# A one-layer language-model tower on one Trainium2 core: every engine's order of work written anew, one elementwise product moved to ScalarE, a shorter start, expert blocks joined earlier to the attention part, and a smaller plan

## The chip, the cores and the metric

The kernel runs on one core of a Trainium2 chip. The metric is the device time of one execution in microseconds, as the median of three runs. The trace is of one further execution. The engines are called here as the profile calls them: PE (TensorE), PEld (its weight loads), DVE (VectorE), ACT (ScalarE), POOL (GpSimd), SP (SyncE, which only issues transfers).

## The reference, cut to what matters

32 sequences of 128 tokens, width 128. An embedding with a keep mask, one causal attention over each sequence (8 query heads, 2 key-value heads, head size 64, latent projections, rotary parts, RMS norms on heads), and 8 expert networks (128 to 512 to 128, exact Gelu) of which each token takes its best two.

```python
h = take(weight * keep / 0.9, words)                     # (32, 128, 128)
h = h + attn(layernorm(h))
#   c_q = rms(x @ W_DQ); q = rms([c_q @ W_UQ, rope(c_q @ W_QR)])
#   c_kv = rms(x @ W_DKV); k = rms([c_kv @ W_UK, rope(x @ W_KR)]); v = c_kv @ W_UV
#   out = (softmax(causal(q k^T / 8)) v + x @ W_VR) @ W_O
h = h + ffn(layernorm(h))
#   n = layernorm(x) * ln_g + ln_b; logits = n @ w_r.T + b_r; best two of 8, gates = softmax
#   ffn = x + sum_k gate_k * (gelu(n @ W1[e_k] + b1[e_k]) @ W2[e_k] + b2[e_k])
```

## The kernel before, in words

**Tiles and stages.** One tile is one sequence: 128 tokens on the partitions. 32 tiles go through an attention pipeline; then 71 blocks of 128 token slots each go through one expert. Nothing is planned by a compiler: each engine has a list of its own, written by hand as a function `step(st, u)` with one `if active(st, AT[name])` for each operation. `AT[name]` is the lag: at step `st` the operation works on tile `st - AT[name]`. Order on an engine is the order of these `if`s; semaphores (one for each operation, counting tiles) tie the engines together.

**The attention pipeline.** POOL gathers each tile's embedding rows and keep values by indirect DMA (`gather`), two for a tile. DVE takes layer-norm statistics (`ln1_stats`, `ln1_mv`, `ln1_x`); all inverse roots of a step are made together: ACT takes a logarithm and an exponential (L785, L787), and DVE does one Newton step in three small operations (`norm_n1`, `norm_n2`, `norm_rs`, L1121 to L1134). DVE writes the normalised row `xn` (L1166); PE turns it, ACT copies it out (`xnT`); PE multiplies it by folded weights (`proj_q` and `proj`, two matmul instructions each: L618, L649); ACT squares (L822 to L831) and copies `v`; DVE sums the squares (`q_squares` L1216, `k_squares` L1221), applies the rotary tables (`rope_b` L1231 and L1232, `rope_a` L1045) and collects the arguments of the norms (`head_x`, L1056 to L1069, six operations each waiting for the last). POOL adds the rotary half (`rope`, L387) and scales the keys (`k_norm`, L393). PE turns queries and keys, ACT copies them (`qT`, `kT` L810), PE makes the scores of all eight heads in one buffer `sc` (L661, L666), DVE takes the row maxima (`row_max`, L1237) and `neg_max` (L1035), ACT the exponentials (L768 and others), POOL divides (`probn`, L400, L408), PE turns the probabilities, ACT copies them (`pT`), PE multiplies by values and by the output weights (`oT_ps`, `attn`), DVE adds the row (`h1`) and takes the second layer norm. Every fourth tile DVE ranks four tiles' tokens by expert (`pick`, `both`, `rank`, `slot`), and POOL writes each token twice, by indirect DMA, to the list of its expert in HBM (`list_rows`).

**The start.** DVE sets ten constants before it casts the word indices; POOL then issues 4 gathers, makes constants, and issues 18 more (`GATHERED = 22`) before its first step; it issues 3 in each later step. SP issues the 4.5 MB of expert weights straight after the small weights. The first tile's rows reach `proj` through lags of up to 5.

**The expert blocks.** A plan (`plan_a` for the first 33 blocks, after 20 tiles; `plan_b` for the other 38, after all 32) computes on DVE which expert and which rows each block has; `plan_b` compares all blocks with all 24 segments in 128x912 operations, over nine blocks. SP loads block `t`, PE turns it (L706), ACT applies gain and bias (L868), DVE copies the expert's first-layer weights (`copy_weights`, L1338, ring of 3), PE makes the hidden layer (L713, 8 matmul records), ACT the Gelu (L877), PE the output (L721, 8 records), DVE adds the bias (`take`, L1354), POOL scatters it (L450, ring of 8). The last attention steps are called between the first blocks. ACT's Gelu needs another table than its exponentials and logarithms; it is first used behind the last logarithm of the last tile. At block 16 DVE begins to finish the residual rows (`finish`), and from block 52 it mixes the two expert rows of a token (`mix`), which SP loads; the last group of tiles is 28 to 31.

## Time and profile before

| | us |
|---|---|
| three runs, median (lowest, highest) | 534.28 (533.87, 534.95) |
| the profiled execution, its own time | 530.82 |
| the profiled execution, its span | 529.0 |
| busy: PE / DVE / ACT / POOL | 409.9 / 408.9 / 366.4 / 306.6 |

The span runs from the first to the last instruction. The tables of the trace give times from the start of the span. A busy sum is a mean over very different stages, so the stages have to be read one by one.

### The profile page before, as it was taken

How to read it: one execution, taken by the hardware profiler on the slowest of the kernel's cores; microseconds unless marked ns; L12 is line 12 of the kernel's file. 1: busy time of each engine (PE TensorE's matmuls, PEld its weight loads, DVE VectorE, ACT ScalarE, POOL GpSimd, SP SyncE). 2: the span in 40 equal slices, each digit the busy share in tenths (PEclk: the TensorE clock that was granted, in tenths of full speed). 3: DMA queues.
4: the chain of work that ended last, by engine and by line, in shares of the span. 5: the costliest groups of instructions: out<-in, count | busy, mean ns of one | idle time of the engine just before them, and what ended most of it. 6: DMA issues, size and time to landing. Idle time of an engine off the chain costs nothing. (4 is left out here: it accounts for less than half of the span.)

```text
span 529.0 us, 12766 instructions
## 1 busy us (share of the span) xinstructions
PE 409.9 (77%) x2854; PEld 299.5 (57%) x2884; DVE 408.9 (77%) x1664; ACT 366.4 (69%) x1362; POOL 306.6 (58%) x344
## 2 busy tenths in 40 slices
PE   3237878787787787788788688856998999999970
PEld 1114544544444444455455355444987999999960
DVE  3445998999999999999999999854784665667753
ACT  0114888788788788788887788864665777777751
POOL 5774665666666656656556456551777754545531
PEclk9968999999999999999999999997999999999996
DMA  5930000000000000000000000200233233244553
GB/s 135 313 74 22 7 17 11 12 11 11 12 11 12 21 26 16 21 23 11 22 12 20 13 11 17 58 16 27 70 79 81 90 93 84 72 137 146 162 170 96
DMA packets 35450, 29.67 MB, mean 56 GB/s; under 512 B 9336, under 2 KB 30656, under 8 KB 35376
## 3 DMA queue, kind: packets, MB, share of 16 engines
q1 hardware_dynamic: 27680, 17.74, 12.7%
q0 software_dynamic: 6368, 11.04, 6.5%
q8 instruction: 27, 0.44, 0.4%
q14 instruction: 47, 0.39, 0.3%
q10 hardware_dynamic: 1328, 0.06, 0.2%
HBM read 16.81 MB, written 12.01 MB: 54 GB/s over the span
## 5 line engine op out<-in xcount | busy, mean ns | idle before, releaser
L450 POOL DMA_INDIRECT slots_y<-ysb,y_idx x71 | 71.0, 1000 | 65.9 <-DVE ysb L1354 59.6
L877 ACT ACTIVATE hid_b<-pj,ws 128x128 f32<-128x128 f32 x284 | 81.0, 368 | 40.4 <-PE pj L713 40.4
L713 PE MATMUL pj<-xsT_b,ws 128*128 128x128 f32 x568 | 78.5, 282 | 6.8 <-issue 5.4
L713 PEld LDWEIGHTS pj<-xsT_b,ws 128*128 128x128 f32 x568 | 70.6, 195 | 9.7 <-issue 7.8
L376 POOL DMA_INDIRECT listed_x<-hn_all,pos_all x64 | 64.9, 1014 | 16.5 <-issue 14.9
L768 ACT ACTIVATE prob<-sc,nmax,norm_w 128x128 f32<-128x128 f32 x128 | 56.9, 462 | 10.3 <-DVE nmax L1035 10.3
L1338 DVE COPY ws<-w1x 128x644 f32 x71 | 36.8, 519 | 34.3 <-DVE ysb L1354 33.4
L610 PE MATMUL pt<-pT_b,vt 128*64 128x512 f32 x128 | 35.1, 620 | 31.2 <-ACT pT_b L852 31.2
L393 POOL TENSOR_TENSOR qh<-qh,norm_w 128x128 f32<-128x128 f32 x32 | 12.8, 401 | 62.6 <-DVE norm_w L1134 62.5
L408 POOL TENSOR_TENSOR probn<-prob,linv 128x512 f32<-128x512 f32 x32 | 33.3, 1040 | 25.5 <-DVE linv L1197 25.4
L846 ACT ACTIVATE pT_b<-pt,norm_w 128x512 f32<-128x512 f32 x32 | 22.0, 687 | 35.5 <-PE pt L675 35.5
L618 PE MATMUL pj<-w_proj,xnT_b 128*128 128x512 f32 x64 | 37.6, 671 | 8.4 <-DVE qh L1045 4.0
L721 PE MATMUL qo<-w,hid_b 128*128 x288 | 39.2, 280 | 5.0 <-ACT hid_b L877 5.0
L1237 DVE TENSOR_REDUCE rmax<-sc 128x8 f32<-128x1024 f32 x32 | 38.7, 1211 | 2.3 <-PE sc L666 2.3
L666 PEld LDWEIGHTS sc<-kT_b,qT_b 64*128 64x128 f32 x512 | 31.4, 189 | 13.9 <-issue 13.9
L721 PEld LDWEIGHTS qo<-w,hid_b 128*128 128x128 f32 x288 | 35.9, 196 | 5.3 <-issue 5.3
L721 PE MATMUL sc<-w,hid_b 128*128 x280 | 37.8, 279 | 0.0
L366 POOL DMA_INDIRECT uval_all<-in_L_tok_mask_u,words_T x32 | 30.6, 957 | 12.4 <-issue 7.0
L636 PE MATMUL pt<-wo,oT_b 128*128 128x136 f32 x256 | 36.2, 285 | 2.0 <-ACT oT_b L776 1.9
L666 PE MATMUL sc<-kT_b,qT_b 64*128 64x128 f32 x512 | 37.5, 286 | 0.1
L387 POOL TENSOR_TENSOR qh<-qh,rope_bb 128x320 f32<-128x320 f32 x32 | 28.1, 879 | 15.3 <-DVE qh L1045 15.0
L868 ACT ACTIVATE xsT_b<-ms,b_col,g_col 128x128 f32<-128x128 f32 x71 | 33.5, 472 | 4.0 <-PE ms L706 3.9
(225 smaller groups left out, 1136.6 us busy)
## 6 DMA issues: line engine op xcount, KB each, us to landing
xs<-listed_x SPq DMA_DIRECT2D x71, 65.0 KB
y<-slots_y SPq DMA_DIRECT2D x32, 128.0 KB, 2.3
w1x<-in_L_ffn_W SPq DMA_DIRECT2D x1, 2048.0 KB, 10.1
out<-res_all SPq DMA_DIRECT2D x32, 64.0 KB
slots_y<-ysb,y_idx POOLq DMA_INDIRECT x71, 2.5
listed_x<-hn_all,pos_all POOLq DMA_INDIRECT x64, 2.3
listed_x<-spare SPq DMA_DIRECT2D x15, 65.0 KB
uval_all<-in_L_tok_mask_u,words_T POOLq DMA_INDIRECT x32, 2.4
```

Source lines behind the costliest of these rows:

```text
L376: pool.indirect_dma_start(listed_x, bass.IndirectOffsetOnAxis(ap=pos[:, k, i:i + 1], axis=0), hn[:, i, :], None).then_inc(s[f"listed{int(i ...
L450: pool.indirect_dma_start(slots_y, bass.IndirectOffsetOnAxis(ap=y_idx[:, n % OR:n % OR + 1], axis=0), ysb[:, n % OR, :], None).then_inc(y_ ...
L610: last = pe.matmul(pt[g * HD:(g + 1) * HD, 0:512], vt[:, b4, g * HD:(g + 1) * HD], pT[:, b, g * 512:(g + 1) * 512], start=True, stop=True)
L618: pe.matmul(pj[:, 0:512], xnT[:, b, :], w_proj[:, 0:512], start=True, stop=True).then_inc(s["proj_q"], 1)
L636: pe.matmul(at, oT[:, b, c, :], wo[:, c, :], start=(c == 0), stop=False)
L666: last = pe.matmul(sc[:, at:at + P], qT[r, b, c, :], kT[r, b, :], start=False, stop=(c == G - 1), skip_group_check=True)
L713: last = pe.matmul(pj[:, b * 512 + c * P:b * 512 + (c + 1) * P], ws[:, n % WR, c * P:(c + 1) * P], xsT[:, b, :], start=True, stop=True)
L721: last = pe.matmul(y_bank(n)[:, 0:P], hid[:, b, c, :], w2[:, bass.ds(e * (FC * P) + c * P, P)], start=(c == 0), stop=(c == FC - 1))
L768: last = act.activation(prob[:, b, h * P:(h + 1) * P], sc[:, h * P:(h + 1) * P], ACT.Exp, bias=nmax[:, b, h:h + 1], scale=norm_w[:, n, RS, ...
L877: last = act.activation(hid[:, b, c, :], pj[:, b * 512 + c * P:b * 512 + (c + 1) * P], ACT.Gelu, bias=ws[:, w, C_B1 + c:C_B1 + c + 1])
L1237: dve.tensor_reduce(rmax[:, b, :], sc[:].rearrange("p (h k) -> p h k", k=P), AX.X, ALU.max, negate=True).then_inc(s["row_max"], 1)
L1338: dve.tensor_copy(ws[:, t % WR:t % WR + 1, :], w1x[:, bass.ds(e, 1), :]).then_inc(s["w1_copy"], 1)
```

## The change: what it does

- **Order and lags.** All `step` functions are written in a new order with new lags (0 to 10 in place of 1 to 15). A tile's squares, norms, key scaling, scores, `row_max` and `neg_max` now belong to one DVE step.
- **Work moved between engines.** The normalised row `xn` is an ACT Identity with scale `krs` and bias `shift`; `shift` is a new DVE operation of one column. The copies `v` and `xnT` go from ACT to DVE. Two dependent operations of `head_x` become one (the k sum takes its epsilon from an extra column of `sqk`). Results of the norms are kept in a table for all tiles (`rs`), so nothing is copied to `ln2`. `pick` and `slot` are one operation each for both choices.
- **The start.** `words_T` is cast right after its transpose; most constants are made later. `GATHERED` is 10, the ring of rows 12, embedding rows go ahead of keep values. Two small weights go to ACT's queue. SP waits for the fourth `row_max` before it issues the expert weights.
- **Joining the stages.** ACT's first Gelu (and its table) stands right behind the last exponentials. The last three tiles' second norms no longer use ACT's logarithm: DVE makes their roots in ten small operations from an integer guess (`late_roots`), during blocks 5 to 7; their logits, ranks and slots follow in blocks 8 to 15.
- **The plan.** `plan_b` puts one block on one partition, sums over 32 segments in small operations, and PE spreads the result by one matmul with a diagonal. It has four stages of tiles (20, 28, 30, 32).
- **The blocks and the end.** Rings: weights 4, outputs 10, slot pairs 10; weights are copied two blocks ahead of use by `take`; `y_idx` goes with `take`; POOL lists one row set for a block. The mixing of tiles 20 to 27 is spread; their loads are issued before the remaining stores. The last tiles are mixed as 28 and 29, then 30 and 31; ACT's queue shares the last loads and stores.

```diff
@@ lags
-    "oT_ps": 7, "proj_q": 4, "qT_ps": 5, "attn": 7, "kT_ps": 5, "proj": 4, "xnT_ps": 3, "scores": 5,
...
+    "xnT_ps": 0, "proj_q": 1, "proj": 1, "qT_ps": 2, "kT_ps": 2, "scores": 3, "pT_half_ps": 4, "pT_ps": 4, "oT_ps": 4,
+    "attn": 4, "rank_ps": 8,
+    "norm_exp": 0, "xn": 1, "squares": 2, "squares_q": 2, "qT": 2, "kT": 3, "exp0": 3, "exp3": 3, "exp6": 3, "pT_half": 4,
...
-GATHERED = 22
-ROWS = 16
+LATE_LN2 = 29
+GATHERED = 10
+ROWS = 12
-YR = 8
-WR = 3
-OR = 8
+YR = 10
+WR = 4
+OR = 10
-    CUTS = (20, 28, NT)
+    CUTS = (20, 28, 30, NT)
@@ POOL, one step
-                if gathered[0] < 2 * NT:
-                    gather(DMAS)
...
+                transfers(st, 1)
...
+                transfers(st, 2)
@@ SP
+            sp.wait_ge(s["row_max"], U)
+            sp.dma_start(w1x[:, :, 0:F], W1.rearrange("e d f -> d e f")).then_inc(s["experts_in"], 16)
@@ ACT
+                if active(st, AT["xn"]):
+                    i, b = st - AT["xn"], (u - AT["xn"]) % U
+                    act.wait_ge(s["shift"], i + 1)
+                    reused(act, "xnT_ps", i, U)
+                    act.activation(xn[:, b, :], res[:, i, :], ACT.Identity, bias=shift[:, b:b + 1],
+                                   scale=krs[:, b:b + 1]).then_inc(s["xn"], 1)
...
+            def at_probs(st):
+                if st == STEPS:
+                    turn_block(1)
+                    gate_exp(slice(0, LATE))
+                    hide(0)
@@ DVE, plan
-                    signal(dve.tensor_tensor(p_cmp[:], iota_b[:].unsqueeze(2).to_broadcast([P, NL, SEG]), wide(p_end[:]), ALU.is_ge))
...
+                    signal(dve.tensor_scalar(p_on[:], p_end[:], iota_p[:, 0:1], None, ALU.is_le))
...
+                    dve.wait_ge(s["plan_ps"], 1)
+                    dve.tensor_copy(block_ef[:, NA:NB], pt[:, NL:2 * NL])
@@ DVE, blocks
+            for t in range(FFN2, STEPS_C):
+                index(t - FFN2)
+                take(t - FFN2)
+                copy_weights(t + WR - FFN2)
```

POOL's new order of one step: k_norm, probn, probn_half, one transfer, rope, two transfers. DVE's: rope_b, kv_x, rope_a, ln2_mv, k_squares, top, q_squares, top_idx, ln2_x, kv_inv, k_x, ln1_stats, keep, q_x, ln1_mv, head_x, ln1_x, pick, both, hn, norm_n1, logit_x, norm_n2, rank, logit_in, norm_rs, keep_rs, inv_half, shift, inv_sum, slot, h1, v, ln2_stats, xnT, slot_f, row_max, logits, neg_max. PE's: scores, pT_half, pT, oT_ps, proj_q, rank, attn, qT_ps, proj, kT_ps, xnT_ps. ACT's: xn, kT, squares, squares_q, pT_half, pT, three exponentials, oT, three exponentials, logarithm and exponential of the norms, two exponentials, qT. `proj` of tile n+1 waits for `logit_x` of tile n, as before.

## Rows read from the trace of the kernel before

**Rows 1.** Windows by stage: length, busy us (instructions) of each engine, PE clock, DMA.
```profile
0.00:45.60 45.60, 17.57 (x56) 9.09 (x57) 17.41 (x85) 6.80 (x26) 31.22 (x47) 0.85 0.58 157
...
191.00:240.00 49.00, 39.08 (x250) 23.56 (x255) 46.56 (x198) 39.22 (x155) 30.24 (x34) 1.00 0.06 20
...
346.60:373.50 26.90, 17.56 (x106) 14.43 (x107) 14.13 (x82) 14.87 (x47) 10.44 (x11) 0.81 0.09 26
373.50:402.00 28.50, 27.08 (x230) 25.63 (x229) 21.61 (x73) 19.73 (x67) 22.10 (x22) 1.00 0.32 81
402.00:440.00 38.00, 34.77 (x305) 34.07 (x304) 21.52 (x74) 26.62 (x89) 24.83 (x26) 1.00 0.29 87
440.00:470.00 30.00, 30.00 (x269) 30.00 (x268) 18.47 (x62) 23.53 (x80) 15.12 (x16) 1.00 0.26 74
...
500.00:517.80 17.80, 13.32 (x110) 12.43 (x109) 11.76 (x46) 10.73 (x33) 7.69 (x8) 1.00 0.55 161
```

**Rows 2.** The tile rmax: durations min/median/max in ns, first and last start.
```profile
L1237 DVE TENSOR_REDUCE rmax<-sc x32: 1205/1209/1225, 45.6 to 346.6; 128x8 f32<-128x1024 f32 x32
```

**Rows 3.** Timeline of the start: start, length, what, idle before it and releaser.
```profile
5.71 1.11 POOL L366 DMA_INDIRECT uval_all<-in_L_tok_mask_u,words_T  x1 [4.16 <-DVE words_T L915]
...
16.21 0.15 DVE L1093 TENSOR_SCALAR keep_all<-uval_all 128x1 f32<-128x1 f32 x1 [5.07 <-DMA res_all<-in_L_tok_weight,words_T]
...
39.30 0.87 POOL L387 TENSOR_TENSOR qh<-qh,rope_bb 128x320 f32<-128x320 f32 x1
...
45.60 1.23 DVE L1237 TENSOR_REDUCE rmax<-sc 128x8 f32<-128x1024 f32 x1 [0.91 <-PE sc L666]
```

**Rows 4.** Timelines of DVE and of POOL in one late attention step.
```profile
203.87 0.17 DVE L1035 TENSOR_TENSOR nmax<-rmax,norm_w 128x8 f32<-128x8 f32 x1
...
205.38 1.45 DVE L1065 SCALAR_TENSOR_TENSOR norm_x<-norm_x,small 128x2 f32<-128x2 f32 x1
...
208.30 0.18 DVE L1134 SCALAR_TENSOR_TENSOR norm_w<-norm_w 128x16 f32<-128x16 f32 x1
...
205.93 0.87 POOL L387 TENSOR_TENSOR qh<-qh,rope_bb 128x320 f32<-128x320 f32 x1
208.62 0.40 POOL L393 TENSOR_TENSOR qh<-qh,norm_w 128x128 f32<-128x128 f32 x1 [1.82 <-DVE norm_w L1134]
```

**Rows 5.** Three DVE lines by source: durations min/median/max in ns.
```profile
L1166 DVE TENSOR_SCALAR xn_b<-res_all,mv,krs x32: 346/1073/1145, 21.9 to 324.9; 128x128 f32<-128x128 f32 x32
L1216 DVE TENSOR_REDUCE ss<-sq x32: 658/662/687, 26.0 to 336.4; 128x8 f32<-128x512 f32 x32
L1231 DVE TENSOR_TENSOR rope_bb<-pj,sin x32: 304/308/325, 27.9 to 337.4; 128x160 f32<-128x160 f32 x32
```

**Rows 6.** Timeline of an early step, from one tile's exponentials to the next's.
```profile
57.34 0.46 ACT L768 ACTIVATE prob<-sc,nmax,norm_w 128x128 f32<-128x128 f32 x1
...
61.33 0.40 POOL L393 TENSOR_TENSOR qh<-qh,norm_w 128x128 f32<-128x128 f32 x1 [1.76 <-DVE norm_w L1134]
...
62.24 0.38 ACT L810 ACTIVATE kT_b<-ms,qk_w 128x128 f32<-128x128 f32 x1
...
63.17 0.13 PEld L661 LDWEIGHTS sc<-causal,ident_b 128*128 128x128 bf16 x2 [0.17 <-issue]
...
66.25 0.17 DVE L1035 TENSOR_TENSOR nmax<-rmax,norm_w 128x8 f32<-128x8 f32 x1
...
66.66 0.46 ACT L768 ACTIVATE prob<-sc,nmax,norm_w 128x128 f32<-128x128 f32 x1
```

**Rows 7.** Timeline of ACT at its first Gelu.
```profile
364.35 1.28 ACT L877 ACT_TABLE_LOAD   x1
...
365.64 1.14 ACT L877 ACTIVATE hid_b<-pj,ws 128x128 f32<-128x128 f32 x4
```

**Rows 8.** Groups by line: one of plan_b's five wide operations.
```profile
L1004 DVE TENSOR_REDUCE block_ef<-p_val 128x38 f32<-128x912 f32 x1 | 1.1, 1104 | 0.0
```

**Rows 9.** Timeline of POOL: the last scatter.
```profile
517.78 0.97 POOL L450 DMA_INDIRECT slots_y<-ysb,y_idx  x1 [0.31 <-DVE ysb L1354]
```

More of the change, by code:

```diff
@@ L55 @@
+    "plan", "plan_diag", "plan_ps", "root", "blocks", "list_ends", "padded", "listed0", "listed1", "gate_exp", "gates",
 )
[L59 removed]
+PREP_SCALED, PREP_LATENT, PREP_ROUTER, PREP_ROWS, PREP_CENTRE, PREP_TURNED, PREP_WOR, PREP_ALL = 3, 5, 9, 13, 15, 17, 18, 19
 AT = {
[L63 to L71 removed]
@@ new lines @@
+    "xnT_ps": 0, "proj_q": 1, "proj": 1, "qT_ps": 2, "kT_ps": 2, "scores": 3, "pT_half_ps": 4, "pT_ps": 4, "oT_ps": 4,
+    "attn": 4, "rank_ps": 8,
+    "norm_exp": 0, "xn": 1, "squares": 2, "squares_q": 2, "qT": 2, "kT": 3, "exp0": 3, "exp3": 3, "exp6": 3, "pT_half": 4,
+    "pT": 4, "oT": 4,
+    "keep": 0, "ln1_stats": 0, "ln1_mv": 0, "ln1_x": 0, "norm_n1": 0, "norm_n2": 0, "norm_rs": 0, "keep_rs": 0, "shift": 0,
+    "xnT": 0, "v": 1, "rope_b": 2, "kv_x": 2, "rope_a": 2, "k_squares": 2, "q_squares": 2, "kv_inv": 2, "k_x": 2, "q_x": 2,
@@ L72 @@
+    "head_x": 2, "logit_x": 2, "row_max": 2, "neg_max": 2, "inv_half": 3, "inv_sum": 3, "logit_in": 4, "h1": 4,
+    "ln2_stats": 4, "ln2_mv": 5, "ln2_x": 5, "logits": 5, "top": 6, "top_idx": 6, "pick": 6, "both": 6, "hn": 6, "rank": 8,
+    "slot": 8, "slot_f": 9,
+    "rope": 2, "k_norm": 3, "probn": 4, "probn_half": 4, "list": 10,
 }
 G_HEAD, G_LN2 = 2, 5
-DMAS = 3
-GATHERED = 22
-RS = 4
-ROWS = 16
+LATE_LN2 = 29
+GATHERED = 10
+ROWS = 12
 XR = 8
-YR = 8
-WR = 3
-OR = 8
+YR = 10
+WR = 4
+OR = 10
@@ L426, in _ @@
                                base=0, pattern=[[0, G], [-1, P]], channel_multiplier=1).then_inc(s["consts"], 1)
+            gather(GATHERED - 4)
+            for st in range(AT["rope"], AT["rope"] + 3):
+                step(st, st % U)
             pool.affine_select(out=before[:], in_=before[:], compare_op=ALU.is_gt, fill=0.0, base=0,
```

1410 lines of the change are left out of this document (757 added, 653 removed).

## The prediction

> **What bounds the kernel now.** I read the windows by stage first, because four very different stages are added up in the busy sums. The attention part is the largest: the first and the last `row_max` are 301.0 us apart, so a tile costs 301.0/31 = 9.71 us [rows 2]. In a window of it DVE is busy 46.56 of 49 us (95%), PE and ACT 80%, POOL 62% [rows 1]. So DVE looks like the bound, and the timelines say what it is busy with: in the step shown an operation on two columns takes 1.45 us and ends as POOL's product ends (205.93 + 0.87 = 206.80) [rows 4], and `xn` takes a median 1.07 us where its shortest is 0.35 [rows 5]. That is waiting inside an instruction, 1.1 (1.45 less about 0.3, estimated) and 0.7 us here.
>
> Three stretches beside it do little work. The first `row_max` starts only at 45.60 us; POOL's first `rope` starts at 39.30, behind 25 gathers, and DVE waited 5.07 us for the second tile's row while the expert weights were in flight [rows 3]. From the last `row_max` (346.6) to 373.5 PE is busy 17.56 of 26.9 us, at a mean granted clock of 0.81 [rows 1]. In the blocks PE is the bound: 30.00 of 30 us busy, 269 matmul records, 17 to a block, so 1.90 us for a block; the windows around it hold fewer. After the last scatter (517.78) 11.2 us are left to the end of the span [rows 9].
>
> **The start.** POOL's order changes from 25 gathers ahead of the first `rope` to 11 (10 and one in the step). 33.6 us lie between its first gather and `rope` [rows 3]; with some 2.4 of them for constants a gather is 1.25 us, and 14 fewer give 17.5. The index cast comes earlier by part of the 4.16 us that POOL waited; I take 2. POOL could then start `rope` at 19.5 or so. DVE and PE are the later ones there: rows landing at about 8.6 (issued 2 us earlier, embedding first), norm, folded weights, `proj` at the lower clock (the stage's mean is 0.85), squares, rotary: I lay that out to 20.3. From `rope` to `row_max` it was 6.3 us; now two gathers stand between `rope` and `k_norm` (2.5), and less work elsewhere: 7.7. So the first `row_max` is at 28, 17.6 earlier. Between it and the second stand constants on DVE that were made earlier before (about 2.3) and PE at 1.2 GHz: I give 3.5 back. Net **-14** (bounds -10, if PE and rows hold it, to -17). The weights wait for the fourth `row_max`; their transfers then fall beside attention steps that move little, and they are wanted only some 270 us later.
>
> **An attention step.** Here I follow the loop of one tile, not the busy sum, because in the new order all of a tile's squares, norms, scores and maximum lie in one DVE step, one behind another.
> Before, from `neg_max` (203.87) to `norm_rs` (208.30): 4.43 us, and `k_norm` starts 0.32 after it. From `k_norm` to the copy `kT` 0.91, to the first weight load of the scores 0.93 more, from there to `neg_max` 3.08 [rows 4, 6]. Sum 9.67.
> After, the first part loses the stall (1.1 to 1.3), one dependent operation (0.2) and the operations that ACT's round trip now hides (`hn` and a copy, 0.6). It gains `rope_b` (2 x 0.31, less overlap: 0.46), `q_squares` (0.66: 0.58), `k_squares`, `ln1_stats` and small ones (0.6), and the open round trip to ACT (0.5 to 0.7). That is 4.43 - 2.0 + 2.3 = 4.75. `k_norm` then 0.32. On PE `proj` (0.9) stands ahead of `kT_ps` and waits for `logit_x`, which lies between the Newton operations: `kT` starts 0.96 behind `k_norm` in place of 0.91. `kT` is 0.38 long and the scores are next on PE: 0.43 in place of 0.93. Scores to `neg_max` 3.08. Sum 9.54; group steps add 0.1. Early steps, without second norms, 0.45 less; before they took 66.66 - 57.34 = 9.32 [rows 6].
> So the step gains only about 0.1 to 0.2 us, although DVE sheds 1.5 us: its own sum falls to about 7.4, and the difference becomes idle time ahead of `row_max`. `xn` on ACT costs nothing: ACT has 20% free and it fits between `qT` and `kT`; if that cover fails it is about 0.4 a step. `v` and `xnT` (2 x 0.3 on DVE) fill the wait for the scores. POOL's sequence (keys 0.4, two products of 1.04, rotary 0.87, three transfers at 1.25) ends 0.2 before the next `k_norm`. For 30 steps: **-4** (bounds -13 to +9, that is 0.3 to 0.45 a step either way).
>
> **Do the locks go?** The operations that stalled had two SBUF inputs or were a wide fp32 `tensor_scalar`, and stalled exactly while a POOL product ran [rows 4, 5]. The new places put `k_x` about 0.2 us behind the end of `rope`, and the others beside transfers or behind their own input, so I take no stall. The Trainium skill (SBUF — State Buffer, Who interferes with whom) says that a DVE instruction with two SBUF inputs blocks fully against a GpSimd one that reads SBUF, and the later to issue waits: by that rule `k_x`, `norm_n1`, `norm_n2`, `norm_rs` and `neg_max` are all exposed when POOL runs late; the trace's 1.45 us agrees. That is rival C.
>
> **Joining the stages.** From the last `row_max` to steady blocks: 26.9 us now [rows 1], since the Gelu table (1.28 us, loaded at 364.35) stands behind the last tile's logarithm, and block 0 is held until 365.64 [rows 7]. After, S being that `row_max`: exponentials from S+1.7, with `turn_block` and `oT` to S+6.1, table, Gelu of block 0 S+7.9 to 9.1, the last tile's copies to 10.7, Gelu of block 1 to 12.4, last `attn` S+15, output of block 2 at about S+16.3. **-10.5** (bounds -6, if PE's clock falls as in that window, to -14, which is all but PE's own work of 13). In these rows a load and the Gelu behind it are 1.29 us apart, nothing more. The Trainium skill (ScalarE: Activation LUTs, What ACT_TABLE_LOAD costs) has about 1.38 us of drain on top; by it the Gelu would be 1.4 later and the term -9. The trace decides: 1.28.
>
> **The blocks.** Windows from 373.5 to 517.8 hold 68.7 blocks; at 1.90 that is 130.5 of 144.3 us, so 13.8 are lost: 2.8 in 373.5 to 402 (the plan's wide operations, 1.10 us each [rows 8], ahead of weight copies), 3.9 to 440, 5.5 in the last window [rows 1]. The plan goes to small operations and weights are copied a block earlier: -2.3. Deeper output ring and one listing a block: -2.4. Loads ahead of stores for tiles 20 to 27, so that `mix` no longer holds `take`: -3. New roots, logits and ranks on DVE: +1. **-7** (bounds -3 to -10).
> **The end.** Two tiles are left in place of four, on two queues; of 11.2 us scatter, load and store latency stay: **-2.4** (-1 to -4).
>
> **Sum.** -14 - 4 - 10.5 - 7 - 2.4 = -38. Span 491; the profiled execution's own time 530.82 - 38 = 493. The median of the runs is 0.65% above that execution: **496 us**.
>
> **The rivals.**
> A, the sum above: 0.50, its own range 487 to 504.
> B, DVE's busy share is the true bound and the loop slackens with it: the step follows the other engines (80% of 9.7 = 7.8, with waits 8.7), 30 steps give -30 in place of -4: 469. For it: 95% busy. Against it: the loop's latencies above. 0.13.
> C, slower: the lock moves into the loop. POOL has only 0.2 us of slack; if it runs late, its product meets `k_x` or a Newton operation, and each step takes a stall like the present 1.45. The place is DVE between `neg_max` and `norm_rs`. The other terms give 34, so it decides from 34/30 = 1.13 us a step above the present 9.71; at 1.45 a step it gives 534.3 - 34 + 43.5 = 544. For it: the 1.45 us [rows 4]. 0.04.
> D, a smaller form of it, a step 0.3 to 0.6 us longer than now (POOL's seven operations, or `kT` behind `xn` on ACT): +9 to +18 in place of -4: 509 to 518. 0.18.
> E, the joining does not do what it says, since block rows or PE's lower clock hold the first blocks: its term is lost: 507. 0.12. The remaining 0.03 is lost gain all round, near the old time.
>
> **How the numbers follow.** The likeliest gives 496. The terms' bounds together are about +-12; the range also reaches E and the near part of D, and the upper half of B: **480 to 511**. About 0.2% is what a measurement of this kernel can tell from no change. Slower needs C or a mishap in every term: 0.05; the same 0.01; faster 0.94.
>
> **What would show it.** First `row_max` near 28 and the second near 41. `row_max` spaced 9.4 to 9.7, DVE busy some 78%, with idle time ahead of `row_max` released by the scores, and no two-column operation over 0.5 us. `xn` on ACT 0.4 to 0.47. A Gelu table load within 7 us of the last `row_max`; blocks spaced 1.90 soon after it, and no plan operation over 0.3. The last scatter some 9 us before the end. I am wrong if the spacing leaves 9.3 to 9.8 (either way it is worth 30 us for each 1 us), if the start stays behind rows rather than POOL, or if PE is at 1.2 GHz through the first blocks.

## The result, and the profile after

Each ratio below is the time of a kernel over the time of the kernel before, both run on the same chip, with a 95% interval.

| | us, median (lowest to highest) | ratio to before |
|---|---|---|
| the changed kernel | 515.26 (512.88 to 518.23) | 0.965 (0.960 to 0.970) |
| the same, in a later session | 516.55 (515.20 to 521.99) | 0.973 (0.968 to 0.977) |
| the kernel before, first session | 534.08 (533.26 to 534.95) | |

So the change gains 15 to 19 us. I had forecast 38 (496 us, 480 to 511). The profiled execution took 518.23 us with a span of 516.5, against 529.0 before: 12.5 less, where 38 had been forecast for the span.

The tile rmax after (durations in ns, first and last start), to be read beside [rows 2]:

```profile
L1357 DVE TENSOR_REDUCE rmax<-sc x32: 1224/1225/1226, 28.1 to 334.1; 128x8 f32<-128x1024 f32 x32
```

Windows of the changed kernel, to be read beside [rows 1] (length, busy us and instructions of PE, PEld, DVE, ACT and POOL, granted clock, DMA share, GB/s):

```profile
28.10:53.20 25.10, 17.51 (x95) 11.74 (x96) 15.16 (x67) 14.48 (x57) 13.02 (x21) 0.79 0.04 9
191.00:240.00 49.00, 39.75 (x264) 24.76 (x264) 38.00 (x199) 40.57 (x154) 32.28 (x36) 1.00 0.07 21
334.10:361.00 26.90, 22.48 (x168) 19.65 (x167) 12.77 (x50) 19.64 (x61) 14.12 (x15) 0.94 0.18 49
361.00:389.50 28.50, 25.67 (x214) 25.08 (x213) 16.23 (x76) 18.43 (x61) 18.04 (x19) 0.94 0.26 71
389.50:427.50 38.00, 31.59 (x259) 30.65 (x259) 19.50 (x77) 22.72 (x76) 23.50 (x24) 0.96 0.30 81
427.50:457.50 30.00, 30.00 (x269) 29.96 (x268) 17.16 (x62) 23.27 (x79) 14.70 (x16) 1.00 0.27 73
487.50:505.30 17.80, 16.88 (x136) 15.45 (x134) 11.88 (x43) 11.99 (x41) 8.83 (x9) 1.00 0.54 153
```

The first row_max comes at 28.1 in place of 45.6 [rows 2], and the attention step has lost DVE as its busiest engine: 38.00 us of 49 where [rows 1] had 46.56. But from the last row_max to the end of the span it is 182.4 us in both kernels (334.1 to 516.5, 346.6 to 529.0). There the forecast had 20 us of gain. The two windows from 361 to 427.5 show where: PE is busy 57.3 of 66.5 us, with 473 matmul records, where the same stretch of [rows 1] had 61.9 us and 535 records. The steady blocks behind them are as before (30.00 of 30 us, 269 records).

One late attention step, from one neg_max to the next tile's row_max:

```profile
178.67 0.16 DVE L1372 TENSOR_TENSOR nmax<-rmax,rs_all 128x8 f32<-128x8 f32 x1
179.13 0.46 ACT L908 ACTIVATE prob<-sc,nmax,rs_all 128x128 f32<-128x128 f32 x1
...
181.94 0.20 DVE L1257 TENSOR_SCALAR norm_x<-mv 128x1 f32<-128x1 f32 x1
...
182.25 0.22 ACT L933 ACTIVATE norm_w<-norm_x 128x16 f32<-128x16 f32 x1
...
183.25 0.18 DVE L1303 SCALAR_TENSOR_TENSOR rs_all<-norm_w 128x16 f32<-128x16 f32 x1
183.57 0.40 POOL L415 TENSOR_TENSOR qh<-qh,rs_all 128x128 f32<-128x128 f32 x1 [0.16 <-DVE rs_all L1303]
184.43 0.37 ACT L874 ACTIVATE kT_b<-ms,qk_w 128x128 f32<-128x128 f32 x1
...
186.81 1.23 DVE L1357 TENSOR_REDUCE rmax<-sc 128x8 f32<-128x1024 f32 x1 [1.24 <-PE sc L702]
```

No operation of one or two columns takes over 0.5 us any more, against 1.45 in [rows 4]. DVE stands idle 1.24 us ahead of row_max. Both were forecast.

The joining of the stages; row_max of the last tile is at 334.07 (S):

```profile
338.42 0.90 DVE L1446 COPY ws<-w1x 128x644 f32 x2 [2.91 <-issue]
339.06 1.89 PE L665 MATMUL pj<-xsT_b,ws 128*128 128x128 f32 x8 [1.97 <-DVE ws L1446]
...
343.74 1.28 ACT L846 ACT_TABLE_LOAD   x1
345.04 1.15 ACT L846 ACTIVATE hid_b<-pj,ws 128x128 f32<-128x128 f32 x4
...
353.72 1.06 PE L686 MATMUL qo<-w,hid_b 128*128 x8
```

DVE is idle 2.91 us ahead of its first copy of weights, waiting for "issue", that is for nothing the profile shows. PE waits for that copy, then runs block 0 at half speed (1.89 us for 8 matmuls). The table comes at S+9.7, the output of block 2 at S+19.7, against S+27.0 in the kernel before.

The half speed is the granted clock, not the copy. Below are PE's windows from about S+5 on (length, busy us and matmuls of PE, granted clock, DMA share, GB/s), in the changed kernel and then in the run with DVE's four operations moved (see below), whose edit leaves the reads, the copies and PE's order as they are:

```profile
339.20:342.60 3.40, 3.40 (x17) 0.51 0.00 0
```

```profile
331.70:335.00 3.30, 2.71 (x21) 1.00 0.00 0
```

In both PE had waited for the same copy (1.97 and 1.94 us). Where the clock stayed up, the table came at S+8.0 and the output of block 2 at S+17.7.

The two holes in the blocks (DVE and PE, in order of time):

```profile
369.45 0.54 DVE L1446 COPY ws<-w1x 128x644 f32 x1 [1.70 <-ACT hid_b L846]
...
372.33 0.19 DVE L1093 TENSOR_TENSOR both<-pick_all 128x32 bf16<-128x32 f32 x1
372.58 0.20 PE L596 MATMUL pt<-both,before 128*128 128x48 bf16 x1 [2.04 <-DVE both L1093]
373.71 1.93 PE L665 MATMUL pj<-xsT_b,ws 128*128 128x128 f32 x8
375.43 1.71 PE L686 MATMUL sc<-w,hid_b 128*128 x8
...
390.98 0.72 DVE L1446 COPY ws<-w1x 128x644 f32 x1 [2.37 <-issue]
...
396.46 0.24 DVE L1071 TENSOR_SCALAR p_diag<-ident_f,p_col 128x38 f32<-128x38 f32 x1
396.76 0.45 PE L797 MATMUL pt<-p_diag,ones_f 128*128 128x76 f32 x2 [2.48 <-DVE p_diag L1071]
397.75 1.93 PE L665 MATMUL pj<-xsT_b,ws 128*128 128x128 f32 x8
399.48 1.63 PE L686 MATMUL qo<-w,hid_b 128*128 x8
```

PE's two extra jobs, the rank sums ahead of block 13 and the plan's matmul ahead of block 22, stand in its queue and wait 2.04 and 2.48 us for DVE. Each time the first block behind the wait then takes 1.93 and 1.63 to 1.71 us for work that is 1.06 elsewhere: the clock is at its lower level (mean granted clock 0.57 from 373.7 to 377.3 and from 397.7 to 401.2, 1.00 behind each). In the order of PE's block transposes the spacing is 5.06 + 3.50 and 6.86 + 3.43 us where 1.90 is steady, 11.3 us lost.

What makes DVE late stands in the groups by line, of the kernel before and then of the changed one (busy us, mean ns, idle time ahead of the line and its releasers):

```profile
L1338 DVE COPY ws<-w1x 128x644 f32 x71 | 36.8, 519 | 34.3 <-DVE ysb L1354 33.4 <-issue 0.8
```

```profile
L1446 DVE COPY ws<-w1x 128x644 f32 x71 | 37.6, 532 | 53.3 <-ACT hid_b L846 30.0 <-issue 13.7 <-DVE ysb L1462 9.6
```

The idle time ahead of the weight copies went from 34.3 to 53.3 us. The profile names the Gelu (hid_b) as releaser, but the copy of block t waits for the Gelu of block t - 4, which was done long before. It is work that these tables do not count as busy: DVE reads expert numbers from SBUF into registers. The changed kernel does that four at a time, at every fourth block, where the kernel before read one ahead of each copy; neither the account of the change nor the prediction names it:

```python
if t % U == 0:
    for n in range(t, min(t + U, NB)):
        experts[n] = dve.value_load(block_e[0:1, n:n + 1], min_val=0, max_val=E - 1)
```

The view of the line of the reads has them, in both kernels. A stretch with one piece of four, then all of the kernel before:

```profile
L1443 DVEq TENSOR_LOAD <-block_e x4: 299/304/310, 442.3 to 444.1; - x4
L1443 DVEq FUSED_REGOPS  x4: 183/186/190, 442.6 to 444.5; - x4
```

```profile
L1335 DVEq TENSOR_LOAD <-block_e x71: 299/308/559, 346.7 to 512.0; - x71
```

Four reads start within 1.8 us, so one takes 0.6. A copy with four reads ahead of it has 2.39 us of idle time (sixteen blocks in the steady stretch: 4 x 2.4 + 12 x 0.21 = 12.1; the group there shows 12.5), one with none 0.21. So four reads in a piece are 2.2 us of idle time, 0.55 each.

Two later places: PE waits for the first block that hangs on the second plan, and POOL's last scatter.

```profile
422.95 0.33 PE L653 MATMUL ms<-ident_f,xs 128*128 128x128 f32 x1 [2.56 <-DMA xs<-listed_x]
...
507.43 0.97 POOL L481 DMA_INDIRECT slots_y<-ysb,y_idx  x1 [0.61 <-DVE ysb L1462]
```

The end is 9.1 us behind the last scatter, against 11.2 [rows 9].

### The profile page after: what moved, and what is told of

Its sections match the earlier page's. It is cut to its first block, busy times and chain, and to the rows that moved or that the text cites. A ratio compares the mean times of both kernels' runs of the same rounds, so it can differ in the third digit from the quotient of the medians.

```text
span 516.5 us, 12653 instructions
## 1 busy us (share of the span) xinstructions
PE 413.2 (80%) x2888; PEld 306.3 (59%) x2888; DVE 353.0 (68%) x1661; ACT 369.5 (72%) x1324; POOL 304.5 (59%) x345
## 4 chain that ended last, share of the span: by engine, by line
PE 40%; DVE 22%; issue 17%; ACT 11%; POOL 3%; DMA 2%; DVEq 2%; SPq 2%; ACTq 0%; POOLq 0%
PE pj L665 9%; PE sc L702 7%; PE qo L686 4%; PE sc L686 4%; DVE qh L1183 4%; PE pj L763 3%; PE sc L697 3%; ACT prob L939 2%; ACT kT_b L874 2%; PE pj L737 2%; PE ms L773 2%; ACT prob L920 2%; DVE rope_bb L1169 2%; PE ms L653 1%; ACT xn_b L868 1%
## 5 line engine op out<-in xcount | busy, mean ns | idle before, releaser
L846 ACT ACTIVATE hid_b<-pj,ws 128x128 f32<-128x128 f32 x284 | 81.2, 369 | 34.9 <-PE pj L665 34.8
L1446 DVE COPY ws<-w1x 128x644 f32 x71 | 37.6, 532 | 53.3 <-ACT hid_b L846 30.0
L399 POOL DMA_INDIRECT listed_x<-hn_all,pos_all x64 | 63.8, 996 | 15.1 <-issue 13.9
L894 ACT ACTIVATE pT_b<-pt,rs_all 128x512 f32<-128x512 f32 x32 | 22.0, 687 | 47.5 <-PE pt L711 47.5
L908 ACT ACTIVATE prob<-sc,nmax,rs_all 128x128 f32<-128x128 f32 x96 | 42.9, 464 | 3.7 <-DVE nmax L1372 3.7
L747 PEld LDWEIGHTS pt<-wo,oT_b 128*128 128x128 f32 x256 | 35.5, 199 | 13.2 <-ACT oT_b L915 11.0
L920 ACT ACTIVATE prob<-sc,nmax,rs_all 128x128 f32<-128x128 f32 x96 | 43.1, 463 | 0.0
L763 PE MATMUL pj<-w_proj,xnT_b 128*128 128x456 f32 x64 | 32.9, 597 | 9.5 <-DVE logit_x L1279 9.4
L747 PE MATMUL pt<-wo,oT_b 128*128 128x136 f32 x256 | 37.4, 291 | 0.7 <-ACT oT_b L915 0.7
```

Source lines behind the costliest of these rows:

```text
L399: pool.indirect_dma_start(listed_x, bass.IndirectOffsetOnAxis(ap=pos[:, k, i:i + 1], axis=0), hn[:, i, :], None).then_inc(s[f"listed{int(i ...
L747: pe.matmul(at, oT[:, b, c, :], wo[:, c, :], start=(c == 0), stop=False)
L763: pe.matmul(pj[:, 512:C_END + E], xnT[:, b, :], w_proj[:, 512:C_END + E], start=True, stop=True).then_inc(s["proj"], 1)
L846: last = act.activation(hid[:, b, c, :], pj[:, b * 512 + c * P:b * 512 + (c + 1) * P], ACT.Gelu, bias=ws[:, w, C_B1 + c:C_B1 + c + 1])
L908: last = act.activation(prob[:, b, h * P:(h + 1) * P], sc[:, h * P:(h + 1) * P], ACT.Exp, bias=nmax[:, b, h:h + 1], scale=rs[:, i + G_HEAD ...
L920: last = act.activation(prob[:, b, h * P:(h + 1) * P], sc[:, h * P:(h + 1) * P], ACT.Exp, bias=nmax[:, b, h:h + 1], scale=rs[:, i + G_HEAD ...
```

## The experiments

"Blocks" below is the time from the first to the last of PE's 71 block transposes. It is 166.4 us in the changed kernel and 166.8 in its second run.

### The four reads

**Single reads.** One read, ahead of each copy.

```diff
-                    if t % U == 0:
-                        for n in range(t, min(t + U, NB)):
-                            experts[n] = dve.value_load(block_e[0:1, n:n + 1], min_val=0, max_val=E - 1)
+                    experts[t] = dve.value_load(block_e[0:1, t:t + 1], min_val=0, max_val=E - 1)
```

> The changed kernel with one change: DVE reads the expert number of a block from SBUF when it copies that block's weights, one read a block, in place of four reads at every fourth block. Theory 1 (the four reads in a row, 2.0 to 2.8 us each time, make DVE late, and PE then waits for `both`, `p_diag` and `ysb`): the two holes in the blocks, spacings of 5.06 + 3.50 and 6.86 + 3.43 us where 1.90 is steady, lose most of their 11 us of excess, the mixing stage loses some 4 of its 7.5, the joining about 1: 10 to 15 us faster than the changed kernel, 500 to 505. Theory 2 (PE's two extra jobs simply stand too early in its order, whatever the reads cost): at most 3 us faster, the waits of 2.04 and 2.48 us stay. Theory 3 (the blocks are paced by POOL or transfers): no change.

Measured: 503.59 us, 0.948 (0.945 to 0.951). Blocks 155.0, so 11.4 less. The joining, at S = 330.81:

```profile
337.49 1.28 ACT L846 ACT_TABLE_LOAD   x1
338.79 1.14 ACT L846 ACTIVATE hid_b<-pj,ws 128x128 f32<-128x128 f32 x4
...
347.59 1.06 PE L686 MATMUL qo<-w,hid_b 128*128 x8
```

```profile
L1444 DVE COPY ws<-w1x 128x644 f32 x71 | 36.4, 512 | 34.8 <-DVE ysb L1460 30.6 <-issue 2.8 <-ACT hid_b L846 1.5
```

The first Gelu is at S+8.0 (forecast 7.9) and the output of block 2 at S+16.8 (forecast 16.3). The idle time ahead of the copies is 34.8 us, as before the change. The two holes shrink to 3.13 + 1.99 and 4.45 + 3.39; PE's first wait falls from 2.04 to 0.29 us, of the second 1.64 are left. Theory 1 holds, theories 2 and 3 fall. The joining gains for two reasons: the copy is earlier, and in this execution the clock stays up there.

**Reads in twos.**

```diff
-                    if t % U == 0:
+                    if t % 2 == 0:
...
-                        for n in range(t, min(t + U, NB)):
+                        for n in range(t, min(t + 2, NB)):
```

> The changed kernel with the expert numbers read two at a time at every second block. Theory (what counts is how long one piece of DVE's time the reads take, 2.4 us for four): one piece is 1.2 us, the stall ahead of `both` and `p_diag` halves, the first weights are ready 1.2 to 1.8 us earlier: between the changed kernel and single reads, 4 to 7 us faster. Rival (any batch costs, whatever its size): as the changed kernel.

Measured: 511.13 us, 0.961 (0.957 to 0.964); blocks 161.1, halfway between fours and singles. But the total hides two things. The joining has all of the gain of single reads (table at S+6.7, output of block 2 at S+16.5), and the mixing stage most of it. The two holes have none: PE waits 1.52 us at the rank sums (half was expected) and 3.42 at the plan's matmul, more than the 2.48 with fours, and these blocks lose 11.3 us as with fours. The trace shows a pair of reads right ahead of the plan's last operations. So the cost of a piece is not its length alone; it seems to depend also on what stands behind it. The expectation was right in its total, by luck, and wrong in where the gain came from.

**The batch in the kernel before.** The kernel before with its one read a block made four at every fourth block, nothing else.

```diff
-                    e = dve.value_load(block_e[0:1, t:t + 1], min_val=0, max_val=E - 1)
+                    if t % U == 0:
+                        for n in range(t, min(t + U, NB)):
+                            experts[n] = dve.value_load(block_e[0:1, n:n + 1], min_val=0, max_val=E - 1)
```

> The kernel before with one change: DVE's reads of the expert numbers made four at a time at every fourth block. Theory 1: each four cost DVE 2.4 us in one piece where its ring of 3 gives PE little slack, so every fourth block is up to 1 us longer over 17 of them: 6 to 15 us slower than before. Rival (the reads cost nothing that PE would see, since PE bounds the blocks): within 1 us of before.

Measured: 552.23 us, 1.039 (1.036 to 1.041), 21 us slower, more than the 6 to 15 expected. In the steady part three spacings are 1.90 and the fourth 3.44:

```profile
456.07 0.50 DVE L1344 COPY ws<-w1x 128x644 f32 x1 [2.39 <-ACT hid_b L877]
```

```profile
456.67 1.13 PE L713 MATMUL pj<-xsT_b,ws 128*128 128x128 f32 x8 [1.31 <-ACT xsT_b L868]
```

PE starts 0.1 us behind the end of the copy (456.07 + 0.50); the releaser named, xsT_b, had been done for longer.

**The same with a ring of 4 and copies one block earlier.**

```diff
-WR = 3
+WR = 4
...
+            copy_weights(4)
...
-                copy_weights(t + 1)
+                copy_weights(t + 2)
```

> The kernel before with reads in fours, as in the run that was 21 us slower (every fourth block 3.44 us in place of 1.90), and with a ring of 4 for the weights, copied two blocks ahead. Theory (the deeper ring is the cover of the batch in the changed kernel's steady stretch, where PE stayed 30 of 30 us busy): every fourth block falls back to 1.90, and the kernel is within 4 us of before. Rival: the copies stand behind the same reads, still 10 us or more slower.

Measured: 537.64 us, 1.010 (1.007 to 1.013). No spacing in the steady part is above 1.99 any more, and 15 of the 21 us are back; a little more is left than the 4 us expected. So the deeper ring, with its earlier copies, hides the batch in the steady part. What remains against the kernel before stands in the first eleven blocks, at block 33 and in the mixing stage (4.9, 2.6 and 3.0 us of block spacings).

**PE's two jobs later**, with the reads still in fours.

```diff
-        RANK_LAST = PICK + 2
+        RANK_LAST = PICK + 3
-        PLAN_B = RANK_LAST + 3
-        PLAN_PS = PLAN_B + 6
+        PLAN_B = PICK + 5
+        PLAN_PS = PLAN_B + 8
```

> The changed kernel with PE's rank sums one block later (block 14) and its plan matmul two blocks later (block 24); the reads stay in fours. Theory 1 and theory 2 both say that the two waits of PE go, and with them the stretches at the lower clock behind them: 7 to 10 us faster than the changed kernel, while the holes of the mixing stage (3.16, 3.10, 3.95, 3.07 us spacings) stay. Theory 3 (POOL or transfers pace these blocks): no change. What tells theories 1 and 2 apart is the run with single reads.

Measured: 509.39 us, 0.959 (0.955 to 0.963); blocks 159.7, 6.7 less, where the expectation was 7 to 10. The two holes are 1.97 + 3.06 and 3.83 + 2.02, 8 us less; the mixing stage gave 0.7 back (3.71, 4.71 and 2.89 us spacings).

**Both**: single reads and the jobs later.

> Single reads (as in the first run) and, besides, PE's rank sums one block and its plan matmul two blocks later. With single reads PE still waited 1.64 us for `p_diag` and took 4.45 + 3.39 us for two blocks, and 3.13 for one at the rank sums. If these are what is left of the block holes, 3 to 5 us faster than single reads alone (about 0.940 of before); the hole where the second plan's first block is loaded (4.8) and those of the mixing stage stay. Rival: the holes only move to the next thing that waits (`blocks` for SP's loads), no gain over single reads.

Measured: 501.67 us, 0.944 (0.941 to 0.946); blocks 151.8, 3.2 less than single reads. The time moved 2 us, less than the 3 to 5 expected: the profiled execution reached its last row_max 1.8 us later than that with single reads. Within the blocks its joining has block 2's output at S+17.8, 1 us later, with the granted clock at its lower level from S+8.6. The holes are gone (1.92 + 2.07, 2.39).

### The attention step

**DVE's operations into its idle time.** ln2_mv, ln2_x, top and top_idx, 0.41 us of starts, go from between neg_max and the norms to the place ahead of row_max.

```diff
-    "ln2_stats": 4, "ln2_mv": 5, "ln2_x": 5, "logits": 5, "top": 6, "top_idx": 6, "pick": 6, "both": 6, "hn": 6, "rank": 8,
+    "ln2_stats": 4, "ln2_mv": 4, "ln2_x": 4, "logits": 5, "top": 6, "top_idx": 6, "pick": 7, "both": 7, "hn": 6, "rank": 8,
...
```

> The changed kernel with ln2_mv, ln2_x, top and top_idx of DVE's attention step moved from between neg_max and the norms into its idle time ahead of row_max (0.41 us of starts, the same operations). Theory 1 (the step is a loop of latencies from neg_max through the norms to k_norm, kT, scores): the loop gets shorter until POOL, which has 0.16 to 0.36 us of slack, sets it: 0.2 to 0.35 us a step, 5 to 10 us faster than the changed kernel. Theory 2 (DVE's busy sum or PE sets the step): no change, as the sum stays the same.

Measured: 511.34 us, 0.962 (0.959 to 0.965), 2 to 6 us faster than the changed kernel, where the expectation was 5 to 10; from the first to the last row_max 300.6 us in place of 305.4 and 306.0 in the changed kernel's two executions. The steps that were 9.5 to 9.6 became 9.41, and those that were 9.41 stayed, though the idle time ahead of row_max fell from 1.24 to 0.56. So 9.41 is not DVE's: the trace shows ACT without a pause from the first exponential to the logarithm (179.13 to 182.25 in the step above), and norm_x ready 0.1 us ahead of it. That points to two queues of nearly the same length, of which shortening one gives the difference and no more.

**ACT's logarithm behind five exponentials in place of six.**

```diff
-                    for h in range(3, 6):
+                    for h in range(3, 5):
-                    for h in range(6, 8):
+                    for h in range(5, 8):
```

> The run with DVE's four operations moved into its idle time, and ACT's logarithm and exponential of the norms put behind five of a tile's eight exponentials in place of six. In the run without it the steady step stayed 9.41 us, as ACT works without a pause from neg_max to the logarithm. Theory 1 (that queue of ACT is the loop's longest link, POOL's tail behind rope the next with 0.17 us of slack): the steady step falls by 0.15 to 0.2 to about 9.24; 4 to 6 us faster than the run with the DVE move alone. Rival (PE or DVE's sum sets the step): still 9.41.

Measured: 513.76 us, 0.964 (0.962 to 0.967). The steady step fell to 9.34 only, and the start lost 2 us in this execution. No gain can be measured.

**And POOL's transfers two ahead of rope, one behind.**

```diff
-                transfers(st, 1)
+                transfers(st, 2)
                 if active(st, AT["rope"]):
...
-                transfers(st, 2)
+                transfers(st, 1)
```

> As the run before it, and POOL issues two of its three transfers ahead of rope and one behind it, in place of one and two; it stood idle 2.36 us ahead of rope. If POOL's tail (rope 0.86, two transfers of 1.25) is the next link, the step falls by the whole 0.44 us of one exponential: about 8.97 to 9.0; 10 to 13 us faster than the run with the DVE move alone. If something else is next, it stays near 9.24.

Measured: 510.02 us, 0.958 (0.956 to 0.961), against 0.962 for DVE's move alone. The step is 9.34 again, not 8.97: POOL's tail was not the link. ACT in a steady step:

```profile
178.07 0.58 ACT L948 COPY qT_b<-qo 128x512 f32<-128x512 f32 x1
178.53 0.51 ACT L868 ACTIVATE xn_b<-res_all,shift,krs 128x128 f32<-128x128 f32 x1
178.93 0.37 ACT L874 ACTIVATE kT_b<-ms,qk_w 128x128 f32<-128x128 f32 x1
```

kT starts where xn has left ACT, 0.98 us behind k_norm (177.95) in place of 0.86. That suggests that the whole of ACT's queue is now the loop, with xn in it; the last run below tests it.

**xn back on DVE, in the changed kernel.**

```diff
...
-                    dve.tensor_scalar(shift[:, b:b + 1], mv1[:, b, 0:1], krs[:, b:b + 1], -1.0, ALU.mult,
-                                      ALU.mult).then_inc(s["shift"], 1)
+                    dve.tensor_scalar(xn[:, b, :], res[:, i, :], mv1[:, b, 0:1], krs[:, b:b + 1], ALU.subtract,
+                                      ALU.mult).then_inc(s["xn"], 1)
```

> The changed kernel with the normalised row xn back on DVE, one operation of 128 columns in place of the one-column shift. Its place is beside POOL's probn, as before, when it took a median 1.07 us against 0.35 alone. Theory 1 (a DVE operation of this kind is held while POOL's product runs, wherever the order puts them together): xn takes 1.0 to 1.2 us again, the steady step grows by 0.1 to 0.3 us, 3 to 8 us slower. Theory 2 (the stalls were a thing of the old order): xn takes 0.35, and the kernel is within 2 us of the changed one, since ACT is rid of 0.5 us a step that is not on its path.

Measured: 517.88 us, 0.973 (0.969 to 0.978), the same as the changed kernel's second run. The move of xn to ACT was worth nothing by itself. And xn does not stall:

```profile
L1317 DVE TENSOR_SCALAR xn_b<-res_all,mv,krs x32: 345/346/581, 11.9 to 310.4; 128x128 f32<-128x128 f32 x32
```

The median is 346 ns, against 1073 in [rows 5]. In the new order POOL's probn waits for inv_sum, which is behind xn in DVE's queue, so the two cannot meet (xn 172.96 to 173.31, probn from 173.48). Before, probn started at 208.98 and xn at 209.03, and xn lasted as long as probn. By the rule of the Trainium skill (SBUF — State Buffer, Who interferes with whom), the later to issue waits; in the step shown xn agrees with it. The run here is no test of it, as they do not meet. It shows a product beside which xn does not wait: k_norm runs from 172.82 to 173.23, and xn still takes its shortest time.

### The start, the second plan and the mixing

**Expert weights issued at the start.**

```diff
-            sp.wait_ge(s["row_max"], U)
```

> The changed kernel, but SP issues the 4.5 MB of expert weights straight after the small weights, as before, in place of waiting for the fourth row_max. Theory (their transfers hold up the first rows, as in the kernel before, where DVE waited 5.07 us for the second tile's row): the first row_max falls from 26 to 28 us back to 29 to 32, 2 to 5 us slower than the changed kernel; steps 4 to 8 stay 9.4 to 9.6, as they are with the weights in flight. Rival (the start was POOL's 25 gathers alone): no change.

Measured: 518.60 us, 0.973 (0.970 to 0.976). The first row_max is at 27.7, all steps as in the changed kernel. The rival holds so far: with 10 gathers ahead, when the weights are issued makes no difference. That the gathers made the start long is read from the traces (25 of them, 1.25 us apart, up to the first rope; now 11); no run puts them alone back.

**The changed kernel again**, as the base of the last two.

> The changed kernel itself, unchanged, beside the others on one chip: 0.965 to 0.972 of before. It sets the base for the runs with early weights (0.973) and with xn on DVE (0.973), whose traces show the same spacings of row_max and of the blocks as the changed kernel's. If it comes near 0.970, these two edits made no difference; if 0.965, each cost 4 us.

Measured: 516.55 us, 0.973. The two edits cost nothing; 0.965 and 0.973 together are the changed kernel's own spread between sessions.

**The listing from block 15 and stores eight blocks behind**, on top of single reads and later jobs.

```diff
-        ROUTED = RANK_LAST + 4
+        ROUTED = RANK_LAST + 1
-                    if mixed_at(i) + 6 == t:
+                    if mixed_at(i) + 8 == t:
```

> Single reads and PE's two jobs later, and two more edits for the block holes that are left: POOL may list the last group's rows from block 15 on in place of 18, and SP stores a finished tile when it loads the block eight after it, in place of six. Theory: the hole at the second plan's first block (4.5 + 2.7 + 2.8 us for three blocks) came from the last listing, which ends 6 us before that block is due, and falls by 2 to 4 us; the mixing holes (2.8, 2.6, 3.1, 2.5) came from SP's loads queued behind stores that wait for DVE, and fall by 2 to 3 us: together 4 to 7 us faster than the run with the two edits before. Rival (both are the transfers' own time): no change.

Measured: 500.46 us, 0.936 (0.932 to 0.940); blocks 150.5, 1.3 less, where 4 to 7 were expected. Two of the mixing holes closed (2.62 and 3.11 to 1.99 and 1.93), one opened (1.89 to 2.61); the hole at block 33 stayed. SP's queue (start and length of a run of issues):

```profile
380.15 15.36 SPq L522 DMA_DIRECT2D xs<-listed_x  x9
396.28 8.09 SPq L532 DMA_DIRECT2D listed_x<-spare  x8
406.63 5.37 SPq L522 DMA_DIRECT2D xs<-listed_x  x5
```

The last listing is issued at 398.8, but SP writes eight rows of padding, 8.09 us with their register reads, behind the load of block 32, and loads block 33 only when they have landed, at 406.63. PE waits 2.64 us for it.

**All edits together**: single reads, later jobs, DVE's, ACT's and POOL's moves.

> All of it: single reads, PE's two jobs later, DVE's four operations in the idle time, ACT's norms behind five exponentials, POOL's transfers two ahead of rope and one behind. If the parts are independent (attention about -13, blocks about -13 against the changed kernel), 486 to 491 us, 0.915 to 0.925 of before. If the attention part's gain is lost where the stages join, 495.

Measured: 496.96 us, 0.934 (0.931 to 0.937); 5 us less than the block edits alone, 6 to 11 us more than I expected, as the attention part gave less.

**These, the listing and store edits, and the first plan's wide operations ahead of row_max, over two steps.**

```diff
...
             def step(st, u):
-                plan_in_step(st)
...
+                plan_in_step(st)
                 at_max(st)
                 if active(st, AT["row_max"]):
...
```

> The run with all five edits, and with the two of the run before this one, and the first plan's wide operations (2.0 us in one place of DVE's step) split over two steps and put ahead of row_max, where DVE is idle. In the steps that hold them the spacing was 10.1 and 12.3 in place of 9.35; theory: they fall to 9.7 and 10.5, 2 to 3 us; with the blocks' part 4 to 7 us: 486 to 491 us, 0.915 to 0.925 of before. Rival (only the block part moves): 492.

Measured: 491.39 us, 0.921 (0.918 to 0.924). The two plan steps fell from 10.10 + 12.29 to 9.54 + 9.57.

**SP's padding rows ahead of block 26**, in one piece.

```diff
             for t in range(NA):
+                if t == 26:
+                    sp.wait_ge(s["list_ends"], 1)
+                    for k in range(E):
+                        r = sp.value_load(list_end[0:1, k:k + 1], min_val=0, max_val=E * STRIDE - P)
+                        sp.dma_start(listed_x[bass.ds(r, P), :], spare[:, k, :]).then_inc(s["padded"], 16)
                 load_block(t)
```

> The run with all edits, and SP writes the eight rows of padding ahead of its load of block 26, in place of behind its load of block 32. In the two runs before, the hole at block 33 stayed 4.73 us with the listings done 8 us earlier; SP's eight reads and transfers took 8.09 us behind the load of block 32, which itself waits for block 24. Theory: that queue is the cause; the hole goes, 2.5 to 4 us faster than the run with all edits, about 0.915 of before. Rival (the plan's own time or the last listing sets it): still 4.7.

Measured: 491.60 us, 0.925 (0.922 to 0.928), no gain. The hole at block 33 is gone (1.93) and one of 5.40 has come at block 26. The queue is the cause; its length is the problem, wherever it stands.

**One padding row ahead of each of blocks 25 to 32.**

```diff
             for t in range(NA):
+                if 0 <= t - 25 < E:
+                    k = t - 25
+                    sp.wait_ge(s["list_ends"], 1)
+                    r = sp.value_load(list_end[0:1, k:k + 1], min_val=0, max_val=E * STRIDE - P)
+                    sp.dma_start(listed_x[bass.ds(r, P), :], spare[:, k, :]).then_inc(s["padded"], 16)
                 load_block(t)
```

> The run with all edits, and SP's eight padding rows written one ahead of each of its loads of blocks 25 to 32. In one piece ahead of block 26 they moved the hole from block 33 (4.7 us) to block 26 (5.4), so the total did not move. Theory (SP's 8 us in one piece are more than its lead): spread, at about 1.05 us each beside a load of 0.6 in a block of 1.90, they cost nothing: neither hole, 2.5 to 4 us faster than the run with all edits, about 0.915 of before, 486 to 489 us. Rival (SP has no room even for one a block): a row of small holes, same time.

Measured: 487.15 us, 0.916 (0.914 to 0.918). Neither hole is left; blocks 143.9.

**The same with xn on DVE.**

> As the run beside it, with xn back on DVE. In the changed kernel that made no difference, as ACT had room there; with the step at 9.34 us ACT works without a pause from neg_max to qT, then xn, then kT. Theory (ACT's queue is now the loop's longest link, and xn stands in it ahead of kT): the steady step falls by 0.1 to 0.3 us, 3 to 8 us faster. Rival (another link is as long): still 9.34.

Measured: 481.38 us, 0.904 (0.901 to 0.906), 6 us faster. From the third row_max on a step is 9.22 us on average, where the run beside it has 9.42, and xn takes 347 ns. The same edit that made no difference in the changed kernel is worth 1.2% here, as expected if ACT has become the longest queue. This is the fastest version: 0.904 of before, where the changed kernel is 0.965 to 0.973.

## Why the prediction was wrong

The forecast had span 491; it was 516.5, a miss of 25.5 us. Term by term, in the profiled executions:

| term | forecast | measured | miss |
|---|---|---|---|
| start, to the third row_max (65.0 to 53.2) | -14 | -11.8 | 2.2 |
| attention steps, third to last (281.6 to 280.9) | -4 | -0.7 | 3.3 |
| joining, S to the output of block 2 (27.0 to 19.7) | -10.5 | -7.3 | 3.2 |
| blocks, from there to the last scatter (144.2 to 153.7) | -7 | +9.5 | 16.5 |
| end (11.2 to 9.1) | -2.4 | -2.1 | 0.3 |

Only the blocks' term lies outside its own bounds (-3 to -10); the other four fell short inside theirs.

**The failed step is the blocks' term**, and in it what I wrote of plan and weight copies: "The plan goes to small operations and weights are copied a block earlier: -2.3". I priced when the copies are made and not what they are made of. The reads of expert numbers stand in no term, though their line could be asked for in the trace of the kernel before: there one read a block leaves 0.48 us of idle time ahead of a copy (34.3/71), while four in a piece are 2.2 us. I had also taken "New roots, logits and ranks on DVE: +1" for the whole price of that work, and had not asked what PE's in-order queue waits for at its two new jobs. The runs show what stood in its place: with single reads the stretch from the output of block 2 to the last scatter is 146.0 (7.7 less), with PE's jobs later as well 140.9 (5.1 less). These two are 12.8 of the 16.5 us. With all edits it is 134.3, where 137.2 was forecast. The difference lies mostly in SP's queue: its padding rows (the hole at block 33, which one row a block closes) and, in the mixing stage, stores ahead of loads. There the last 16 block spacings lose 7.7 us in the changed kernel against 3.0 before, so that "mix no longer holds take: -3" was at least partly a wait moved.

**The joining's layout was right; it lacked the reads and met the lower clock.** With single reads and the clock up its times come out within 0.5 us of the forecast. Of the 3.2 us missed, the reads are about 1: with the clock up the output of block 2 is at S+17.6 to 18.0 with fours (three runs) and at S+16.8 with singles. The rest is the granted clock. In eight kernels with reads in fours PE waits the same 1.83 to 1.99 us for the first copy; in five of them, the changed kernel among them, the clock then falls and the output comes at S+19.4 to 19.7. So rival E, which named PE's lower clock, happened in a small part, some 1.9 us of its 10.5. Why the clock falls there in one kernel and not in another is open. The table took 1.28 us, and the Gelu started 1.30 us behind the table's start: nothing more lay between them, as the term had it.

**The attention step was right in the loop, and its cause incomplete.** The 27 steps from the third row_max that hold no plan are 9.56 us on average, forecast 9.54 with 0.1 for groups. The term still fell short, because the base was wrong: I took 9.71 for a step before, which counts the first steps and the first plan's. The same 27 steps were 9.63 before, so the gain is 0.07 each, 1.9 in all, and the plan's two steps, which I had left out, give 1.2 of it back (21.5 before, 22.7 now). Of the causes, the DVE chain was as forecast (neg_max to norm_rs 4.58, forecast 4.75), but ACT's unbroken queue from neg_max to the logarithm was as long (the run with DVE's four operations moved), and I had called ACT 20% free. "xn on ACT costs nothing" held in the changed kernel, and stopped holding as soon as the rest was shorter. Rivals B, C and D did not occur.

**One reading of the stalls was wrong.** I wrote that the stalled operations waited exactly while a POOL product ran, and that the 1.45 us agrees with the rule that the later to issue waits. By [rows 4] that operation started at 205.38 and the product only at 205.93, 0.55 later; it ended with the product all the same. So here the earlier of the two was held, and what held it in its first 0.55 us is open.

**The start was right in its times**: rope at 20.27 (forecast 20.3), first row_max 28.1 (28), and the weights' transfers are not its cause. Then the second row_max is 14.8 us later in place of 13, and the third 10.3 where before had 9.3, with PE's clock at 0.79. The end was right.

## What to carry to other kernels

A register read from SBUF is work of its engine that no busy row shows: look for it as idle time ahead of the instruction that uses it, ask the trace for the source line of the read, multiply by how many stand in one piece, and spread them. The same goes for a queue that only issues transfers: eight of them in one piece moved a hole, one a block closed it. When a job is put into an in-order queue, price it by the latest engine that it waits for, and by what that engine does in the blocks just before. And a gain in one chain of a balanced loop is only the distance to the next queue; the edit that is worth nothing today can be worth 1% once the others are done.

## What the runs showed of the hardware that I had not expected

- A register read on DVE takes 0.6 us (four start from 442.3 to 444.1). One ahead of a copy shows as 0.32 us of idle time (0.53 against 0.21), since it starts beside the operation before it; in a piece of four each shows 0.55.
- After PE's waits of 2.04 and 2.48 us for DVE the granted clock fell and one block's matmuls took 1.93 and 1.63 to 1.71 us in place of 1.06; a wait of 2.56 us for a transfer (422.95) was followed by a block at full speed. Behind the same wait of 1.83 to 1.99 us for the first copy of weights it fell in five kernels and stayed up in three. I cannot say what makes the difference.
- The releaser that the profile names can be wrong where the real wait is a register read: 30.0 us of idle time stood under the Gelu.
- A DVE operation on two columns that started 0.55 us ahead of a POOL product (205.38 and 205.93) ended with it after 1.45 us, while xn on DVE in the changed kernel, which started 0.14 us into another POOL product (172.96 and 172.82), took its shortest time, 0.35 us.
